# Accumulating expert results as soon as they are computed, and applying two layer norms on ScalarE

**Trace summary.** The page is one execution under the profiler, slowest core; times in us unless marked ns, Lnnn a source line. Parts: engine busy times, 40 slices in busy tenths (PEclk is TensorE's granted clock), DMA queues, the critical chain, the costliest instruction groups (busy, mean ns, idle before and its releaser), DMA issues.

```text
span 3141.9 us, 26531 instructions; the slowest of 8 cores (3131.8 to 3141.9 us)
## 1 busy us (share of the span) xinstructions
PE 1956.0 (62%) x10144; PEld 914.4 (29%) x10144; DVE 995.8 (32%) x1456; ACT 544.4 (17%) x686; POOL 143.3 (5%) x265
## 2 busy tenths in 40 slices
PE   1643465744886459754687457774497655965586
PEld 0221122322332224222233223332242322423233
DVE  1243222243323423143232433224232333324333
ACT  1322101222012210122102220122201211022200
POOL 1000000000000000000000000000000000000000
PEclk8855777866888569875798668885698766977588
DMA  5621454311323013220232103321132302321021
GB/s 176 214 97 63 152 211 161 107 74 40 127 91 117 34 54 142 81 113 14 83 132 107 74 15 127 108 107 54 51 137 81 121 14 80 134 107 74 7 110 78
DMA packets 63346, 303.93 MB, mean 97 GB/s; under 512 B 8172, under 2 KB 8428, under 8 KB 43766
## 3 DMA queue, kind: packets, MB, share of 16 engines
q1 hardware_dynamic: 34326, 163.80, 15.2%
q0 software_dynamic: 28896, 138.43, 11.5%
HBM read 260.26 MB, written 41.94 MB: 96 GB/s over the span
## 4 chain that ended last, share of the span: by engine, by line
PE 53%; DVE 15%; ACT 12%; DMA 11%; issue 8%; DVEq 1%; POOL 0%; ACTq 0%; SPq 0%; POOLq 0%
PE q L934 27%; PE q L747 6%; PE q L384 5%; DMA wb<-ewT 4%; PE q L439 4%; DMA wb<-escr 3%; DMA xtl<-xT 3%; ACT etmp L407 2%; PE q L753 2%; ACT etmp L412 2%; PE q L445 2%; PE q L565 1%; ACT L838 1%; DVE x1f L767 1%; DVE x1f L893 1%
## 5 line engine op out<-in xcount | busy, mean ns | idle before, releaser
L934 PE MATMUL q<-wb,x1t_bf 128*128 128x512 bf16 x4096 | 982.2, 406 | 278.7 <-DVE x1f L899 220.6
L934 PEld LDWEIGHTS q<-wb,x1t_bf 128*128 128x128 bf16 x4096 | 419.1, 103 | 844.5 <-issue 423.8
L899 DVE SCALAR_TENSOR_TENSOR x1f<-q,w_all,x1f 128x1024 f32<-128x1024 f32 x256 | 325.3, 1282 | 428.0 <-PE q L934 428.0
L384 PE MATMUL q<-xt_bf,wb 128*128 128x512 bf16 x1024 | 239.6, 391 | 106.4 <-ACT etmp L412 41.4
L747 PE MATMUL q<-wb,attnTb 128*128 128x512 bf16 x512 | 188.8, 550 | 42.1 <-ACT attnTb L738 42.1
L407 ACT ACTIVATE etmp<-q,bqc_s 128x512 f32<-128x512 f32 x64 | 44.8, 700 | 871.4 <-PE q L384 861.9
L384 PEld LDWEIGHTS q<-xt_bf,wb 128*128 128x128 bf16 x1024 | 101.0, 100 | 239.9 <-issue 130.9
L439 PE MATMUL q<-wb,xt_bf 128*128 128x512 bf16 x512 | 131.4, 415 | 51.7 <-DVE x1f L899 51.7
L200 POOL DMA_DIRECT2D wb<-escr x126 | 67.5, 535 | 1968.3 <-PE q L934 957.3
L565 PE MATMUL q<-qt_bf,ktz 128*128 128x128 bf16 x512 | 55.3, 290 | 158.1 <-DVE qtz L543 141.2
L767 DVE TENSOR_TENSOR x1f<-q,x0c 128x1024 f32<-128x1024 f32 x32 | 39.2, 1225 | 305.7 <-PE q L753 305.7
(11 more groups left out here) (84 smaller groups left out, 1617.5 us busy)
## 6 DMA issues: line engine op xcount, KB each, us to landing
wb<-escr SPq DMA_DIRECT2D x70, 1024.0 KB, 5.0
wb<-escr POOLq DMA_DIRECT2D x70, 1024.0 KB, 7.0
wb<-ewT SPq DMA_DIRECT2D x16, 2048.0 KB
escr<-wb SPq DMA_DIRECT2D x12, 2048.0 KB, 8.3
xtl<-xT POOLq DMA_DIRECT2D x64, 256.0 KB, 3.1
x0c<-x POOLq DMA_DIRECT2D x32, 512.0 KB, 4.2
out<-osb POOLq DMA_DIRECT2D x32, 512.0 KB, 2.9
wb<-escr SPq DMA_DIRECT2D x56, 256.0 KB, 2.9
```

The lines of the kernel that those rows point to most:

```text
L384: fn = lambda e, src=src, k=k, f=f: e.matmul(quad[2 + (f % 4) // 2][:, ((f % 4) % 2) * 512:((f % 4) % 2 + 1) * 512], src[:, k * 1024 + f * ...
L899: e.scalar_tensor_tensor(x1f[:, c * 1024:(c + 1) * 1024], quad[qi][:], w_all[:, c * 8 + e_i: c * 8 + e_i + 1], x1f[:, c * 1024:(c + 1) * 1 ...
L934: fn = lambda e, src=src, k=k, c=c, qi=qi, hh=hh: e.matmul(quad[qi][:, hh * 512:(hh + 1) * 512], x1t_bf[:, c * 1024 + k * 128: c * 1024 + ...
```

**Timings so far.**

- measured: 3143.62 us (3141.36 to 3145.88)
- profiled execution, its own time: 3143.46 us
- its span, slowest core: 3141.9 us
- spans of the 8 cores: 3131.8 to 3141.9 us
- TensorE matmul busy: 1956.0 us, 62%
- VectorE busy: 995.8 us, 32%
- ScalarE busy: 544.4 us, 17%
- mean granted TensorE clock, slowest core: 0.759 of full
- chain that ended last: PE 53%, DVE 15%, ACT 12%, DMA 11%, issue 8%

**Computes.**

```python
q, k, v = phi(x @ Wq.T + bq), phi(x @ Wk.T + bk), x @ Wv.T + bv   # phi = elu + 1, 16 heads of 64
def step(carry, inp):                                             # chunks of 128 rows
    S, z = carry
    qi, ki, vi = inp
    scores = where(mask, einsum('bqd,bkd->bqk', qi, ki), 0)
    num = scores @ vi + qi @ S
    den = sum(qi * (cumsum(ki, axis=1) + z[:, None, :]), axis=-1, keepdims=True)
    return (S + ki^T @ vi, z + ki.sum(axis=1)), num / den
x1 = layernorm(x + attn @ Wo.T + bo)
gates = softmax(x1 @ gate_w.T + gate_b)                           # 8 experts, the best 2 are kept
out = layernorm(x1 + sum_e gate_e * (x1 @ expert_w[e].T + expert_b[e]))
```

**Patch.** Three things change. The list `pend_acc` is gone: the addition that follows a bias step or an expert step is put into VectorE's stream right behind the step. In the first layer norm, ScalarE makes the bf16 copy straight from the unnormalised rows as `x * rstd + (-mean * rstd)`, after a new one-column VectorE operation; VectorE then normalises `x1f` in place, waiting for ScalarE's read, and this is emitted in `tail_b` instead of `tail_chunk`. In the second, the output is normalised by ScalarE instead of VectorE, also after a new one-column operation, and the next chunk's statistics wait for it.

```diff
--- before.py
+++ after.py
@@ -154,6 +154,8 @@
     mnv = [sb(f"mnv{j}", [128, 2], F32) for j in range(2)]
     sdev = [sb(f"sdev{j}", [128, 1], F32) for j in range(2)]
     rstd = [sb(f"rstd{j}", [128, 1], F32) for j in range(2)]
+    nmr = [sb(f"nmr{j}", [128, 1], F32) for j in range(2)]
+    nmr2 = sb("nmr2", [128, 1], F32)
     lnst2 = sb("lnst2", [128, 12], F32)
     mnv2 = sb("mnv2", [128, 2], F32)
     sdev2 = sb("sdev2", [128, 1], F32)
@@ -184,9 +186,6 @@
     qfree = {}
 
     def qwait(qi, halves=(0, 1)):
-        if any(p[2] == qi for p in pend_acc):
-            last = max(i for i, p in enumerate(pend_acc) if p[2] == qi)
-            flush_acc(keep=len(pend_acc) - last - 1)
         evs = []
         for hh in halves:
             evs += qfree.get((qi, hh), [])
@@ -763,7 +762,7 @@
             free_and_feed(3)
         B.wait("DVE", "cpe", vP)
         B.wait("DVE", f"dx0{j}", x0_dma[j])
-        B.wait("DVE", "cdv", stt_guard[c])
+        B.wait("DVE", "cac", stt_guard[c])
         vres = B.op("DVE", lambda e, j=j, c=c: e.tensor_tensor(
             x1f[:, c * 1024:(c + 1) * 1024], quad[0][:], x0c[j][:], ALU.add),
             inc="cdv")
@@ -784,22 +783,27 @@
         vrs = B.op("DVE", lambda e, j=j: e.reciprocal(rstd[j][:], sdev[j][:]),
                    inc="cdv")
         B.wait("DVE", "cdv", vrs)
+        vnm = B.op("DVE", lambda e, j=j: e.tensor_scalar(
+            nmr[j][:], rstd[j][:], mnv[j][:, 0:1], -1.0,
+            ALU.mult, op1=ALU.mult), inc="cdv")
+        if s == 0 and c == 0:
+            emit_tap("x1", x1f[:, 0:1024], [("cdv", vnm)])
+        tail_state[c] = vnm
+
+    def tail_b(s, c):
+        vnm = tail_state[c]
+        j = c % 2
+        B.wait("ACT", "cdv", vnm)
+        B.waits("ACT", x1c_free[0])
+        vcast = B.op("ACT", lambda e, c=c, j=j: e.activation(
+            x1c_bf[:], x1f[:, c * 1024:(c + 1) * 1024], AF.Identity,
+            scale=rstd[j][:, 0:1], bias=nmr[j][:, 0:1]), inc="cac")
+        B.wait("DVE", "cac", vcast)
         vx1 = B.op("DVE", lambda e, c=c, j=j: e.tensor_scalar(
             x1f[:, c * 1024:(c + 1) * 1024], x1f[:, c * 1024:(c + 1) * 1024],
             mnv[j][:, 0:1], rstd[j][:, 0:1], ALU.subtract, op1=ALU.mult),
             inc="cdv")
         x1_apply[c] = vx1
-        if s == 0 and c == 0:
-            emit_tap("x1", x1f[:, 0:1024], [("cdv", vx1)])
-        tail_state[c] = vx1
-
-    def tail_b(s, c):
-        vx1 = tail_state[c]
-        j = c % 2
-        B.wait("ACT", "cdv", vx1)
-        B.waits("ACT", x1c_free[0])
-        vcast = B.op("ACT", lambda e, c=c: e.activation(
-            x1c_bf[:], x1f[:, c * 1024:(c + 1) * 1024], AF.Copy), inc="cac")
         B.wait("PE", "cac", vcast)
         B.waits("PE", qwait(0))
         B.wait("PE", "cdv", v_idb)
@@ -879,32 +883,6 @@
         else:
             B.wait("DVE", "cdv", stt_val[c])
 
-    pend_acc = []
-
-    def flush_acc(keep=0):
-        while len(pend_acc) > keep:
-            kind, c, qi, e_i, vpe = pend_acc.pop(0)
-            B.wait("DVE", "cpe", vpe)
-            if kind == "e":
-                B.wait("DVE", "cdv", w_done[c])
-            acc_wait_dve(c)
-            B.wait("DVE", "dtap", tap_guard[0])
-            if kind == "b":
-                vstt = B.op("DVE", lambda e, c=c, qi=qi: e.scalar_tensor_tensor(
-                    x1f[:, c * 1024:(c + 1) * 1024], quad[qi][:], 1.0,
-                    x1f[:, c * 1024:(c + 1) * 1024], ALU.mult, ALU.add),
-                    inc="cdv")
-            else:
-                vstt = B.op("DVE", lambda e, c=c, qi=qi, e_i=e_i:
-                            e.scalar_tensor_tensor(
-                                x1f[:, c * 1024:(c + 1) * 1024],
-                                quad[qi][:],
-                                w_all[:, c * 8 + e_i: c * 8 + e_i + 1],
-                                x1f[:, c * 1024:(c + 1) * 1024],
-                                ALU.mult, ALU.add), inc="cdv")
-            stt_val[c] = vstt
-            qset(qi, (0, 1), [("cdv", vstt)])
-
     def emit_ffn_bias(c, qi):
         B.waits("PE", qwait(qi))
         B.wait("PE", "cdv", wT_done[c])
@@ -920,7 +898,14 @@
                 B.op("PE", fn)
             else:
                 vpe = B.op("PE", fn, inc="cpe")
-        pend_acc.append(("b", c, qi, 0, vpe))
+        B.wait("DVE", "cpe", vpe)
+        acc_wait_dve(c)
+        B.wait("DVE", "dtap", tap_guard[0])
+        vstt = B.op("DVE", lambda e, c=c, qi=qi: e.scalar_tensor_tensor(
+            x1f[:, c * 1024:(c + 1) * 1024], quad[qi][:], 1.0,
+            x1f[:, c * 1024:(c + 1) * 1024], ALU.mult, ALU.add), inc="cdv")
+        stt_val[c] = vstt
+        qset(qi, (0, 1), [("cdv", vstt)])
 
     def emit_ffn_exp(s, e_i, c, qi):
         mat = 4 + e_i
@@ -940,7 +925,21 @@
                     vpe = B.op("PE", fn, inc="cpe")
                 else:
                     B.op("PE", fn)
-        pend_acc.append(("e", c, qi, e_i, vpe))
+        B.wait("DVE", "cpe", vpe)
+        B.wait("DVE", "cdv", w_done[c])
+        acc_wait_dve(c)
+        B.wait("DVE", "dtap", tap_guard[0])
+        vstt = B.op("DVE", lambda e, c=c, qi=qi, e_i=e_i:
+                    e.scalar_tensor_tensor(
+                        x1f[:, c * 1024:(c + 1) * 1024],
+                        quad[qi][:],
+                        w_all[:, c * 8 + e_i: c * 8 + e_i + 1],
+                        x1f[:, c * 1024:(c + 1) * 1024],
+                        ALU.mult, ALU.add), inc="cdv")
+        stt_val[c] = vstt
+        qset(qi, (0, 1), [("cdv", vstt)])
+        if s == 0 and c == 0 and e_i == NE - 1:
+            emit_tap("ffn", x1f[:, 0:1024], [("cdv", vstt)])
 
     ffn_qi = [0]
     s_cur = [0]
@@ -962,7 +961,6 @@
                 break
             step = ffnq.pop(pick)
             c = step[-1]
-            flush_acc(keep=1)
             qi = ffn_qi[0]
             ffn_qi[0] ^= 1
             if step[0] == "b":
@@ -975,11 +973,14 @@
                     free_and_feed(4 + e_i)
             n += 1
 
+    ln2_prev_vo = [0]
+
     def ln2_out(s):
         for c in range(CPS):
             g = 4 * s + c
             j = c % 2
             B.wait("DVE", "cdv", stt_val[c])
+            B.wait("DVE", "cac", ln2_prev_vo[0])
             B.op("DVE", lambda e, c=c: e.bn_stats(
                 lnst2[:, 0:6], x1f[:, c * 1024: c * 1024 + 512]), inc="cdv")
             vb = B.op("DVE", lambda e, c=c: e.bn_stats(
@@ -994,13 +995,17 @@
             vrs = B.op("DVE", lambda e: e.reciprocal(rstd2[:], sdev2[:]),
                        inc="cdv")
             B.wait("DVE", "cdv", vrs)
-            B.waits("DVE", osb_free[j])
-            vo = B.op("DVE", lambda e, c=c, j=j: e.tensor_scalar(
-                o_sb[j][:], x1f[:, c * 1024:(c + 1) * 1024],
-                mnv2[:, 0:1], rstd2[:, 0:1], ALU.subtract, op1=ALU.mult),
-                inc="cdv")
+            vnm = B.op("DVE", lambda e: e.tensor_scalar(
+                nmr2[:], rstd2[:], mnv2[:, 0:1], -1.0,
+                ALU.mult, op1=ALU.mult), inc="cdv")
+            B.wait("ACT", "cdv", vnm)
+            B.waits("ACT", osb_free[j])
+            vo = B.op("ACT", lambda e, c=c, j=j: e.activation(
+                o_sb[j][:], x1f[:, c * 1024:(c + 1) * 1024], AF.Identity,
+                scale=rstd2[:, 0:1], bias=nmr2[:, 0:1]), inc="cac")
+            ln2_prev_vo[0] = vo
             stt_guard[c] = vo
-            B.wait("POOL", "cdv", vo)
+            B.wait("POOL", "cac", vo)
             vdma = dma("POOL", f"dos{j}", dout[g * 128:(g + 1) * 128, :],
                        o_sb[j][:])
             osb_free[j] = [(f"dos{j}", vdma)]
@@ -1019,7 +1024,6 @@
         proj_core(s)
         if pend_ln2[0] is not None and stage >= 5:
             ffn_drain(pend_ln2[0])
-            flush_acc(0)
             ln2_out(pend_ln2[0])
             pend_ln2[0] = None
         xtbf_free[0] = [("cpe", B.val("cpe"))]
```

**Forecast.** TensorE was taken as the limit in the query and key projections, idle between bursts behind VectorE's queued additions. 3144 - 189 - 25 - 40 - 16 + 16 = 2890 us, plus 10 us for late weights: 2900 us, range 2845 to 2985.

**After the run.** Change in run time: -8.4%.

The changed kernel took 2888.08 us (median of 11 executions) against 3144.24 us before (median of 10). The ratio is 0.9161, 95% interval 0.9128 to 0.9194, that is 8.4% faster, about 264 us. It is lower than the quotient of the medians because it leaves disturbed executions out. The forecast was 2900 us, range 2845 to 2985.

A forecast was written before the change was run, and what follows sets the result against it.

The forecast's parts named there:

- Gaps closed in the projections: Projections: adding at once closes 21 TensorE waits, 137 us, and seven before the value projection, 51.7 us; 189 us go.
- The clock: Projection matmuls run slower after a gap; without gaps about 1.5 us back at each of 28 places, 40 us.
- The first superchunk: Other six expert-step waits, 84 us, placed where VectorE also waits for weights to cast; 25 us of them go.
- Late key weights: Key projection: weights may arrive late, their slot freed only 14 us before they are wanted; 10 us added.
- The first norm: First layer norm: VectorE apply no longer ahead of ScalarE's cast, tiny operation added; 32 times 0.5 us, 16 us gained.
- The second norm: Second norm: apply moves to ScalarE, next chunk's statistics wait; about 2 us more in eight superchunks, 16 us lost.
- The way to no gain that was named: Norm applies: ScalarE table reloads cost 164 us, late weights return 100 us; about 3155 us, chance of within 2% 0.05.

**Why the prediction was right.**

The forecast was 2900 us; measured were 2888.08 us. The main cause of the gain is the place of the expert additions in VectorE's queue: 28 gaps of TensorE in the projections are closed, and the clock no longer falls there. With the additions at once and nothing else changed the kernel took 2873.7 us (ratio 0.9132), with the two norms alone 3148.27 us (1.0013). A kernel that still held the additions back, but queued them ahead of the four feature-map operations of the next projection half instead of behind them, took 2887.55 us (0.9177).

- **Gaps closed in the projections, 189 us forecast.** The forecast counted 21 waits of TensorE before held-back expert steps, 137 us, and seven before the value projection, 51.7 us. Right. VectorE's in-order queue put two additions, whose inputs had long been ready, behind operations that wait for TensorE's next burst and for ScalarE; TensorE then needed the tiles of those very additions. In the trace before, the 21 waits add up to 134.9 of the 220.6 us in that row, and with the 51.7 us they make 187 us. When only the order was mended, 84.1 us in six waits stayed of the 220.6 us, and the 51.7 us went entirely.
- **The clock, 40 us forecast.** The forecast was that after a gap matmuls run slower, at a cost of about 1.5 us in each of 28 places. Right in kind, too small. The granted clock over a stretch of a superchunk's projections was 0.84 of full with the four gaps and 1.00 without. The expert and value matmuls were busy 62.6 us less for the same work. What was mis-sized is the 1.5 us: it is 62.6 / 28 = 2.2 us. In one superchunk 32 matmuls took 9.99, 8.50 and 9.48 us behind gaps and 7.07 us without one, and the value projection's first 16 took 6.09 us instead of 3.62 us: 9.2 us in four places. With only one of the four gaps of each superchunk closed the kernel took 3084.38 us, 64 us less (52 to 76 us), against 44 us for the idle time alone, and the burst behind the closed gap took 7.07 instead of 9.99 us.
- **The first superchunk, 25 us forecast.** Here TensorE's expert steps wait for additions that stand behind casts of weights on VectorE. Too large: the forecast counted 25 of 84 us (85.7 us by the trace before). The wait for additions fell to 42.3 us, but 7.9 us came back as waits for ScalarE's cast of a weight, and the second superchunk's first query matmuls, which had waited 2.0 us at most, now waited 27.6 us for their weights. The kernel with only the order mended (0.9177) against the one that only adds at once (0.9132) makes the term 14 us, with intervals that overlap. These waits say that the fetching and casting of weights is the limit there behind the gaps; no kernel varied it.
- **Late key weights, 10 us forecast.** This was added for key weights whose slot is freed only 14 us before they are wanted. Smaller still: all waits of the query and key projections for fetched weights went from 19.8 to 44.0 us, and the one of 27.6 us, which is counted above, is more than that difference; in the one superchunk read in full the last key weights came 0.31 us late.
- **The first norm, 16 us forecast.** The stretch from the residual addition to the gate's maximum, VectorE's starts, is 15.76, 13.50, 10.45 and 10.44 us for the four chunks before (medians of eight) and 15.34, 12.90, 10.04 and 10.03 us after, 1.84 us a superchunk, 15 us in all. The operation that left the path took 0.81 us, the new one 0.21 us, and ScalarE's pass grew from 1.05 to 1.24 us, which the forecast left out. Little of it reaches the whole time: TensorE's wait for the bf16 copy fell only from 150.9 to 144.7 us, and the kernel with additions at once gained about 2 us by this norm (0.9132 to 0.9126), which the intervals do not settle.
- **The second norm, 16 us of cost forecast.** Right as far as it can be read: the forecast was 2 us more in each of eight superchunks. From the first cast of the transposed keys to the first residual addition the median of seven superchunks went from 41.34 to 43.71 us, 2.4 us, seven times 17 us; with this norm alone put back it is 41.13 us. The whole time gave 11 us (0.9126 to 0.9161; the intervals overlap). The two norm terms, entered as equal and opposite, nearly cancel: with the norms alone changed the ratio is 1.0013, and on top of additions at once they cost some 9 us, within the noise.
- **The way to no gain that was named** was that ScalarE reloads its table around each Identity activation, 164 us, and that late weights return 100 us. Neither happened. Loads before the square roots, the gate's exponential and the first weight cast number 25, 8, 32 and 1 in both profiles. The Trainium skill, page "ScalarE: Activation LUTs", section "Table sets: the hidden batching unit", says that cheap functions such as identity and copy are in every set; by that rule no load was to be expected, and the trace agrees: 66 loads in either.

The terms as measured: 187 us of gaps, 63 us of clock, about 14 us of the first superchunk, and the norms near zero, 264 us together, as the ratio makes it. That they meet to the microsecond is chance: the intervals of the runs are some 10 us either way. The forecast gained 244 us. Its mechanism was right, and part of its closeness was luck, because a clock term too small by 23 us stood beside a first-superchunk term too large by 11 us, and the 10 us for late weights hardly came.

**What to carry to other kernels.**

In a program whose engines run their queues in order, ask of each held-back operation what is emitted in front of it and what that waits for. Holding back the operation that frees a PSUM tile (PSUM is the memory TensorE writes its results to) cost nothing here in the projections while nothing with a later input was put ahead of it. It cost a full gap on TensorE when operations that depend on TensorE's next burst got ahead of it. Price such a gap with the matmuls behind it as well as with its idle time: here a gap of 6.3 to 7.4 us cost some 9 us. Moving work to a less busy engine gained nothing measurable here, where a new semaphore wait and a slower pass stood in the same chain.

**What was not expected of the hardware.**

**The clock fell within a gap of 6.3 us and stayed down for some 6 us of the following burst.** The table by stretch of the kernel before around one gap (us; PE, PEld, DVE, ACT and POOL busy; granted clock; DMA share; GB/s):

```profile
1634.00:1640.00 6.00, 3.26 (x15) 1.11 (x13) 0.00 (x0) 0.00 (x0) 0.54 (x1) 1.00 0.40 131
1641.10:1647.40 6.30, 0.03 (x1) 0.00 (x0) 4.05 (x6) 4.22 (x8) 0.00 (x0) 0.66 0.00 0
1647.50:1651.50 4.00, 4.00 (x10) 1.38 (x11) 1.00 (x1) 0.00 (x0) 0.00 (x0) 0.50 0.00 0
1651.50:1657.20 5.70, 5.70 (x23) 2.36 (x22) 0.00 (x0) 0.00 (x0) 0.00 (x0) 0.83 0.00 0
1657.30:1664.20 6.90, 6.90 (x33) 3.02 (x31) 0.00 (x0) 0.34 (x1) 1.08 (x2) 1.00 0.48 147
```

The clock is full before the gap, although TensorE was busy for only 3.26 of 6.00 us there with short waits for weights. It averages 0.66 over the gap, is 0.50 (1.2 of 2.4 GHz) for the first ten matmuls behind it, and is full again in the next burst. The mean of 0.83 over the rest of the 9.99 us burst is 1.9 of 5.7 us at the low level, so in this burst the clock was low for about 5.9 us after TensorE had begun again. At half speed that costs half of it, 2.9 us: the difference between 9.99 and 7.07 us. The short pauses ahead of the gap, 1.29 and 1.56 us, did not lower it; this gap did.

**An activation with two per-row operands was slower than a copy of the same size.** The 128x1024 cast took 1053 ns with constants, and 1237 ns with its scale and bias read from one-column tiles: 184 ns more. The Trainium skill, page "ScalarE: Activation LUTs", section "What ACT_TABLE_LOAD costs", says that each such operand adds about 93 ns, by which two would add 186 ns (an estimate); the trace agrees.

**The output pass on ScalarE also delayed the next stage.** The end of the second norm in one superchunk, first before and then after (start us, us, what, idle before). `ktz` are the masked keys, `msc_bf` the masked scores, and the last row of each is TensorE's first matmul that needs both:

```profile
1759.19 2.17 ACT L530 ACTIVATE ktz<-kt_bf,pmask_s 128x1024 bf16<-128x1024 bf16 x2
...
1759.72 0.81 DVE L998 TENSOR_SCALAR osb<-x1f,mnv,rstd 128x1024 f32<-128x1024 f32 x1 [0.18 <-DVE rstd L994]
1760.45 2.35 DVE L585 TENSOR_TENSOR msc_bf<-q,maskT_f 128x1024 bf16<-128x1024 f32 x2
...
1761.92 0.21 PE L681 MATMUL q<-vext_bf,msc_bf 128*128 128x65 bf16 x1 [14.32 <-DVE msc_bf L585]
```

```profile
1604.72 1.24 ACT L1003 ACTIVATE osb<-x1f,nmr,rstd 128x1024 f32<-128x1024 f32 x1 [0.74 <-DVE nmr L998]
1605.87 2.17 ACT L529 ACTIVATE ktz<-kt_bf,pmask_s 128x1024 bf16<-128x1024 bf16 x2
...
1608.18 0.22 PE L680 MATMUL q<-vext_bf,msc_bf 128*128 128x65 bf16 x1 [17.84 <-DVE S_f L641]
```

Before, the mask ran under VectorE's pass; now it stands behind the last output pass on ScalarE, and TensorE was idle for 17.84 us instead of 14.32 us. The row names VectorE's sum as the releaser, which ended at 1608.05 us beside the masked keys at 1608.04. But the program lets TensorE wait here for the masked scores, for the state of the chunk before and for the masked keys, and not for that sum, so it was the masked keys. Part of the delay came back: TensorE's later waits for the masked queries, 141.2 us in all before, were 121.2 us after, and 134.0 us with this norm alone put back.
